# Attention products in two row halves of TensorE, with masks, maxima and values regrouped

## The diff under test

Each pair of heads h and h + 1 now shares one column of the query and key stacks: the even head in partitions 0 to 63, the odd head in 64 to 127. A stack has three slots instead of four (high by high, high by low, low by high), and two rows for the maxima against rows of -1. A product of a head uses only its row half (50 partitions for scores, 48 for maxima), and products of the two halves are issued one after the other into different banks. The diagonal mask is added by two 64-column products in the same row half instead of one of 128 columns. Two cells (items) that lie in neighbouring banks and have the same widths are issued interleaved and reduced by one VectorE instruction. The split of the maxima moves to GpSimd, the copy of the transposed rows to ScalarE, and the transpose has 32 columns instead of 128. TensorE takes two units at a time: their scores and cells first, then the values of both.

```diff
+HALF = P // 2
+PAIRS_G = G // 2
+KMAX = 3 * HD
+KSCORE = KMAX + 2
+Q_STACK, K_STACK = (0, 0, 1), (0, 1, 0)
-KMAX = P - 2
-KSCORE = P
...
+        two = y % BANKS % 2 == 0 and y % BANKS + 1 < BANKS and CELLS[y][0] == "chunk"
+        two = two and CELLS[y][:3] == CELLS[y + 1][:3] and widths(y) == widths(y + 1)
+        ops.append((y, y + 1) if two else (y,))
...
-        q_st = [sb(f"q{k}", [KSCORE, G, S], F32R) for k in range(2)]
-        k_st = [sb(f"k{k}", [KSCORE, G, S], F32R) for k in range(2)]
+        q_st = [sb(f"q{k}", [P, PAIRS_G, S], F32R) for k in range(2)]
+        k_st = [sb(f"k{k}", [P, PAIRS_G, S], F32R) for k in range(2)]
...
-            for stack, halves in ((q_st[k], (q_hi, q_hi, q_lo, q_lo)), (k_st[k], (k_hi, k_lo, k_hi, k_lo))):
-                for slot, dram in enumerate(halves):
-                    sp.dma_start(stack[slot * HD:(slot + 1) * HD, :, cols].bitcast(F32),
-                                 dram[rows, cols].rearrange("(h r) n -> r h n", r=HD)).then_inc(landed[k][c], 16)
+            for stack, parts, slots in ((q_st[k], (q_hi, q_lo), Q_STACK), (k_st[k], (k_hi, k_lo), K_STACK)):
+                for a in range(2):
+                    for slot, part_n in enumerate(slots):
+                        first = a * HALF + slot * HD
+                        sp.dma_start(stack[first:first + HD, :, cols].bitcast(F32),
+                                     parts[part_n][rows, cols].rearrange("(p a r) n -> a r p n", a=2, r=HD)[a]).then_inc(landed[k][c], 16)
...
+            def split(n, j, very_first=False):
+                nth = n * TILES_B + (TILES_B - j)
+                wait_apart(pool, max_ready, nth, passed_pool)
+                if not very_first:
+                    wait_apart(pool, cell_psum, n * NI + (ROWS[j] + 1 - NI), passed_pool)
+                pool.tensor_copy(max_h[:], row_max[:].rearrange("p h i -> p (h i)")).then_inc(max_high, 1)
+                pool.wait_ge(max_high, nth)
+                pool.tensor_tensor(max_s[:, j, 1], row_max[:].rearrange("p h i -> p (h i)"), max_h[:].bitcast(F32),
+                                   ALU.subtract).then_inc(max_split, 1)
+                pool.tensor_copy(max_s[:, j, 0], max_h[:].bitcast(F32)).then_inc(max_split, 1)
...
+            def turned(n, j):
+                act.wait_ge(rows_saved, n * (16 * TILES_B) + 16 * (TILES_B - j))
+                act.wait_ge(cell_psum, n * NI + (ROWS[j] + 1))
+                act.activation(max_rows[:, j], ps_m[0:P // TILES_B, ROWS[j] % BANKS, 0:P], ACT.Copy).then_inc(rows_ready, 1)
...
+                    dve.wait_ge(cell_psum, n * NI + y + many)
+                    if len(set(widths(y))) == 1 and len(segments) == 2:
+                        h, i, _, width = segments[0]
+                        ins = dve.tensor_reduce(
+                            part[:, j, i * G:(i + 1) * G, c].rearrange("p (s a) -> p a s", s=2)[:, h:h + many],
+                            ps_m[:, bank:bank + many].rearrange("p a (s n) -> p a s n", n=width), AX_X, ALU.max)
                     else:
...
                         for h, i, first, width in segments:
-                            ins = dve.tensor_reduce(part[:, j, h, i, c:c + 1], ps_m[y % BANKS][:, first:first + width], AX_X, ALU.max)
-                        ins.then_inc(item_done, 1)
+                            r = i * G + h
+                            ins = dve.tensor_reduce(part[:, j, r:r + (many - 1) * apart + 1:apart, c],
+                                                    ps_m[:, bank:bank + many, first:first + width], AX_X, ALU.max)
+                    ins.then_inc(reduced, 1)
...
-                    dve.tensor_scalar(max_h[:], row, -1.0, None, ALU.mult).then_inc(max_step, 1)
-                    dve.wait_ge(max_step, steps + 2)
-                    dve.tensor_copy(neg_max[:, j, 0], max_h[:].bitcast(F32)).then_inc(max_step, 1)
-                    dve.scalar_tensor_tensor(out=neg_max[:, j, 1], in0=row, scalar=-1.0, in1=max_h[:].bitcast(F32),
-                                             op0=ALU.mult, op1=ALU.subtract).then_inc(max_step, 1)
...
-                for h in (2 * half, 2 * half + 1):
-                    ins = pe.matmul(ps_s[half][:, h % 2, first:], k_st[k][:, h, kb * P:(kb + 1) * P],
-                                    q_st[k][:, h, j * TILE + first:(j + 1) * TILE], start=True, stop=True)
+                for a in range(2):
+                    stack = slice(a * HALF, a * HALF + KSCORE)
+                    ins = pe.matmul(ps_s[half][:, a, first:], k_st[k][stack, half, kb * P:(kb + 1) * P],
+                                    q_st[k][stack, half, j * TILE + first:(j + 1) * TILE], start=True, stop=True)
...
+                for nth in range(len(segments)):
+                    last = nth == len(segments) - 1
+                    for y in cells:
+                        h, i, first, width = CELLS[y][3][nth]
+                        query, stack = (j * BLOCKS + i) * P, slice(h % 2 * HALF, h % 2 * HALF + KMAX)
+                        ins = pe.matmul(ps_m[:, y % BANKS, first:first + width], q_st[k][stack, h // 2, query:query + P],
+                                        k_st[k][stack, h // 2, c * TILE:c * TILE + width], start=True, stop=c < j)
+                        if c < j and last:
+                            ins.then_inc(cell_psum, 1)
+                    for part_n in range(2 if c == j else 0):
+                        for y in cells:
+                            h, i, first, width = CELLS[y][3][nth]
+                            a, rows = h % 2, slice(h % 2 * HALF, h % 2 * HALF + HALF)
+                            keys = first + width - P + part_n * HALF
+                            picked = pick[rows, a, HALF:3 * HALF] if part_n == 0 else pick[rows, a, 0:2 * HALF]
+                            ins = pe.matmul(ps_m[:, y % BANKS, keys:keys + HALF], picked, low[rows, a],
+                                            start=False, stop=part_n == 1)
...
-                for u in range(NU):
-                    for piece in range(3):
-                        if piece == 2:
-                            times_v(n, k, pair, u)
-                        elif u + AHEAD < NU:
-                            scores(n, k, u + AHEAD, piece)
...
+                for u in range(0, NU, 2):
+                    scored(u, 0)
+                    scored(u, 1)
+                    ops(u, 0)
+                    ops(u, 1)
+                    scored(u + 1, 0)
+                    ops(u + 1, 0)
+                    scored(u + 1, 1)
+                    ops(u + 1, 1)
+                    times_v(n, k, pair, u)
+                    times_v(n, k, pair, u + 1)
```

More of the change, by code:

```diff
@@ L378, with max_cells @@
 BANKS = 3
-KMAX = P - 2
-KSCORE = P
-def max_items():
-    items = []
+def max_cells():
+    cells = []
     for j in reversed(range(TILES_B)):
[L389 to L395, removed]
+        cells += [("chunk", j, j, [(h, 3, 0, 4 * P)]) for h in range(G)]
+        cells += [("chunk", j, j, [(h, 2, 0, 3 * P), (h, 0, 3 * P, P)]) for h in range(G)]
+        for h in range(2):
+            pair = [(h, 1, 0, 2 * P), (h + 2, 1, 2 * P, 2 * P)]
+            cells += [("chunk", j, j, [x]) for x in pair] if (j, h) == (0, 1) else [("chunk", j, j, pair)]
@@ L396, in max_items @@
         for c in reversed(range(j)):
-            items += [("chunk", j, c, [(h, i, 0, TILE)]) for i in range(BLOCKS) for h in range(G)]
+            cells += [("chunk", j, c, [(h, i, 0, TILE)]) for i in range(BLOCKS) for h in range(G)]
     for j in range(TILES_B):
[L399 to L407, removed]
@@ L408 @@
-LAST_CHUNK = {max(y for y, x in enumerate(ITEMS) if x[0] == "chunk" and x[1] == j): j for j in range(TILES_B)}
-assert NI % BANKS == 0
-RECIPROCALS = 20
[L413 to L423, removed]
+        last = max(y for y, x in enumerate(cells) if x[0] == "chunk" and x[1] == j)
@@ new lines, in max_cells, with widths, max_ops @@
+        cells.insert(min(last + 1 + LATER, len(cells)), ("rows", j))
+    return cells
+CELLS = max_cells()
+NI = len(CELLS)
+assert NI % BANKS == 0 and NU % 2 == 0
+def widths(y):
+    return [x[3] for x in CELLS[y][3]]
+def max_ops():
+    ops, y = [], 0
+    while y < NI:
+        two = y % BANKS % 2 == 0 and y % BANKS + 1 < BANKS and CELLS[y][0] == "chunk"
+        two = two and CELLS[y][:3] == CELLS[y + 1][:3] and widths(y) == widths(y + 1)
+        ops.append((y, y + 1) if two else (y,))
+        y += len(ops[-1])
+    return ops
@@ new lines, with op_plan, vector_time @@
+OPS = max_ops()
+LAST_CHUNK = {max(o for o, x in enumerate(OPS) if CELLS[x[0]][0] == "chunk" and CELLS[x[0]][1] == j): j for j in range(TILES_B)}
+ROWS = {j: CELLS.index(("rows", j)) for j in range(TILES_B)}
+EARLY = next(o + 1 for o, x in enumerate(OPS) if x[0] >= ROWS[TILES_B - 1] + EXTRA)
+REDUCED = [sum(CELLS[x[0]][0] == "chunk" for x in OPS[:o + 1]) for o, cells in enumerate(OPS) for _ in cells]
+REDUCTIONS = REDUCED[-1]
+RECIPROCALS = 20
+def op_plan():
```

(201 more changed lines are left out.)

63 lines of the change are left out of this document (26 added, 37 removed).

## The computation

```python
q = (x @ wq + bq).reshape(B, S, H, hd).transpose(0, 2, 1, 3)
k = (x @ wk + bk).reshape(B, S, H, hd).transpose(0, 2, 1, 3)
v = (x @ wv + bv).reshape(B, S, H, hd).transpose(0, 2, 1, 3)
scores = jnp.einsum('bhqd,bhkd->bhqk', q, k) / jnp.sqrt(jnp.float32(hd))
scores = jnp.where(causal[None, None, :, :], scores, neg)
attn = jax.nn.softmax(scores, axis=-1)
out = jnp.einsum('bhqk,bhkd->bhqd', attn, v)
```

## Baseline

| what | value |
|---|---|
| time, median of 2 runs (lowest to highest) | 3530.55 us (3527.61 to 3533.49) |
| span of the profiled execution | 3529.3 us |
| mean granted TensorE clock | 0.966 |
| TensorE products busy | 3294.7 us (93%) |
| TensorE weight loads busy | 2223.8 us (63%) |
| VectorE busy | 2595.7 us (74%) |
| ScalarE busy | 1502.1 us (43%) |
| GpSimd busy | 507.1 us (14%) |

### Its profile

How to read it: one execution, slowest core, us unless ns; L and a number is a source line. 1 busy time by engine, 2 the same in 40 slices (tenths; PEclk the granted TensorE clock), 3 DMA queues, 4 the chain that set the end, 5 groups by cost and what they waited for, 6 DMA issues and landing times. The chain is left out here.

```text
span 3529.3 us, 60870 instructions
## 1 busy us (share of the span) xinstructions
PE 3294.7 (93%) x19008; PEld 2223.8 (63%) x19008; DVE 2595.7 (74%) x5407; ACT 1502.1 (43%) x1911; POOL 507.1 (14%) x485
## 2 busy tenths in 40 slices
PE   6868999999999999999999999869999999999999
PEld 5644554554555555555555555458888888888888
DVE  7866776776777767777777777277777777777776
ACT  2312555555555555555555565622322222222221
POOL 5660100000010100000001000142111111111110
PEclk9976999999999999999999999989999999999999
DMA  5895322313322331331232231120000010010100
GB/s 188 290 242 78 52 45 49 61 30 56 55 42 43 54 66 33 55 55 35 51 55 44 47 50 40 36 72 25 25 31 26 28 40 25 25 31 25 38 12 13
DMA packets 190208, 200.26 MB, mean 57 GB/s; under 512 B 27952, under 2 KB 127664, under 8 KB 189872
## 3 DMA queue, kind: packets, MB, share of 16 engines
q1 hardware_dynamic: 189872, 196.06, 25.2%
HBM read 126.76 MB, written 69.21 MB: 56 GB/s over the span
## 5 line engine op out<-in xcount | busy, mean ns | idle before, releaser
L729 DVE TENSOR_REDUCE at_part<-at_psm 128x1 f32<-128x512 f32 (+2 forms) x1936 | 1242.5, 682 | 416.9 <-PE at_psm L784 295.3
L673 ACT ACTIVATE at_probs<-at_pss 128x1024 f32<-128x1024 f32 (+3 forms) x1280 | 1100.8, 896 | 915.5 <-PE at_pss L766 912.4
L784 PE MATMUL at_psm<-at_k,at_q 126*128 126x512 f32 (+3 forms) x2560 | 956.5, 421 | 35.2 <-DMA at_k<-k_lo 25.9
L766 PE MATMUL at_pss<-at_q,at_k 128*128 128x512 f32 (+3 forms) x2560 | 768.4, 386 | 74.4 <-DMA at_q<-m_all 50.9
L784 PEld LDWEIGHTS at_psm<-at_k,at_q 126*128 126x128 f32 x2560 | 486.2, 197 | 538.4 <-DVE at_part L729 385.6
L804 PE MATMUL at_pso<-at_probs,at_v 128*32 128x512 f32 (+3 forms) x5120 | 608.0, 547 | 0.1
L766 PEld LDWEIGHTS at_pss<-at_q,at_k 128*128 128x128 f32 x2560 | 459.7, 195 | 177.7 <-issue 67.8
L1031 ACT ACTIVATE fe_silu<-fe_psg 128x512 f32<-128x512 f32 x256 | 153.1, 598 | 896.2 <-PE fe_psu L1254 895.9
L664 POOL TENSOR_SCALAR_AFFINE_SELECT at_probs<-at_probs 128x512 f32<-128x512 f32 x256 | 163.2, 637 | 1857.7 <-ACT at_probs L673 1857.7
L1254 PE MATMUL fe_psg<-fe_x2s,fe_w_ex 128*128 128x512 f32 x1536 | 406.3, 399 | 20.9 <-DVE fe_h_f L1141 11.5
L1254 PE MATMUL fe_psu<-fe_x2s,fe_w_ex 128*128 128x512 f32 x1536 | 402.3, 396 | 0.0
(11 more groups left out here) (118 smaller groups left out, 1782.0 us busy)
## 6 DMA issues: line engine op xcount, KB each, us to landing
v_all<-pr_v SPq DMA_DIRECT2D x64, 256.0 KB, 4.2
at_q<-q_hi SPq DMA_DIRECT2D x128, 128.0 KB, 3.8
at_q<-q_lo SPq DMA_DIRECT2D x128, 128.0 KB, 4.9
at_k<-k_hi SPq DMA_DIRECT2D x128, 128.0 KB, 5.8
at_k<-k_lo SPq DMA_DIRECT2D x128, 128.0 KB, 6.2
at_v<-v_all SPq DMA_DIRECT2D x64, 256.0 KB, 3.9
pr_x<-in_L_attn_x_dram SPq DMA_DIRECT2D x16, 512.0 KB, 4.3
q_hi<-pr_qk_h SPq DMA_DIRECT2D x16, 512.0 KB, 2.8
```

The costliest lines, as they stand in the source:

```text
L673: act.activation(probs[u % RING][:, 2 * half:2 * half + 2, first:], ps_s[half][:, :, first:], ACT.Exp, scale=HD ** -0.5).then_inc(exp_read ...
L729: dve.tensor_reduce(part[:, j, h:h + len(segments), i, c], ps_m[y % BANKS][:, first:first + len(segments) * width].rearrange("p (a n) -> p ...
L766: ins = pe.matmul(ps_s[half][:, h % 2, first:], k_st[k][:, h, kb * P:(kb + 1) * P], q_st[k][:, h, j * TILE + first:(j + 1) * TILE], start= ...
L784: ins = pe.matmul(ps_m[y % BANKS][:, first:first + width], q_st[k][0:KMAX, h, query:query + P], k_st[k][0:KMAX, h, c * TILE:c * TILE + wid ...
```

## Forecast, written ahead of the run

VectorE was taken to bound the attention stage: a floor of about 86 us a group plus 14 us starving, about 101 us, 24.5 us less, times 16 groups: 390 us off, so 3140 us, range 3010 to 3360.

## Timing with the edit

Slower: a run takes 14.2% more time than it did.

The changed kernel takes 4024.01 us (4019.0 to 4029.02, two runs) against 3530.55 us before: a ratio of 1.142, 95% interval 1.133 to 1.151, slower by 493 us. All of it lies ahead of the feed-forward stage: that stage's first gate product starts at 2810.4 us instead of 2313.7, 497 us later, and the span is 498 us longer. The first score products start at 312.1 and 313.5 us, so the loss is in the attention stage.

What follows compares the result with a forecast made beforehand.

Steps and rivals of the forecast that it cites:

- TensorE set the pace before: Attention stage of the old kernel: TensorE runs through nearly all of a 3.06 us unit, VectorE's reductions take 2.48 us.
- products in the two row halves overlap: Attention stage: with full overlap of pairs, scores and maxima fall from 2.07 to about 1.0 us a unit.
- the path moves to VectorE: Attention stage: VectorE becomes the bound, with a floor of about 86 us a group instead of about 94 busy.
- VectorE starves 0.7 us in every two units: Values of two units block TensorE about 2 us, three banks hold at most 1.85 us: 14 us a group.
- the clock stays as it was: TensorE's granted clock in the attention stage: the main sum names no change in it and gives no size.
- The other side: Attention stage: half-filled rows and waiting halve TensorE's clock, about 137 us a group, near 3715 us; chance of slower 0.08.
- TensorE needs about 2.0 us a unit: Attention stage: scores and maxima at about 1.0 us, one shape change serving two units, leave TensorE about 2.0 us.
- The joint reduction of two cells: VectorE in the attention stage: one reduction for two cells saves roughly 0.09 us on about 50 pairs, 4 us a group.

## Looking back

### Why the prediction was wrong

**The main cause.** The change lost 493 us because of two parts of it: its score and maxima products fill 50 and 48 of the 64 rows of a row half and leave the rest unused, which lowers the granted clock, and the values of two units run in one block, which leaves VectorE and ScalarE without work. With the unused rows filled (zeros in the queries against -1 in the keys) and the values of each unit back by themselves, all else kept, the kernel took 3461.8 us against 3528.7 for the kernel before: the loss was gone. Either edit alone gave back about half (3767.9 us with the rows filled, 3781.1 with the values of each unit alone). Both together gave back 562 us, 63 more than the sum of the two, so each loss hid part of the other.

**How the two act.** The granted clock in the middle of the attention stage fell from 0.97 to 0.70, TensorE alternating between its two levels, 1.2 and 2.4 GHz. Two products of one shape took 0.50 us at the full level and 0.80 us at the low one. Filling the unused rows alone, which changes no sum and no order, lifted the clock to 0.85. In the kernel before, taking part of the filling away (80 and 82 rows instead of 126 and 128) lowered it from 0.98 to 0.85 between 1400 and 1800 us and cost 139 us, with TensorE busy 384 of 400 us. The grouped values are the other part: in one case their 16 products took 3.64 us at the low level, and VectorE had nothing to reduce for 3.13 us; at the full level another such block took 1.92 us. This part does not work through the clock alone: with the values of each unit by themselves VectorE was busy 234.77 us between 1400 and 1800 us instead of 223.67, at a clock of 0.70 against 0.73. The waits have a part in the clock as well: with VectorE reducing half of each cell and the rows untouched, the clock rose to 0.81 and the kernel took 3542.2 us. So the loss also passes through VectorE's reductions; that run leaves out half of the maxima's work and is no repair.

The Trainium skill, page "TensorE: Matmul & The Clock Gate", section "Part 1: The HAM clock gate", says that the clock has these two levels and follows how busy the engine has lately been. The levels agree with this trace (0.50 and 1.00); "busy" as the trace records it does not settle it, since from 1380 to 1392 us of the changed kernel products ran without a recorded gap at 0.50, and filling unused rows raised the clock.

**Steps of the prediction, one by one.**

- That TensorE set the pace before: right. It was busy 381.09 of 400 us, and a lower clock at once made that kernel longer.
- That products in the two row halves overlap: right. Two products of 512 columns take 0.50 us at the full level in two halves, and took 0.73 us one behind the other before; with rows filled and values alone, four took 0.73 us.
- That the path moves to VectorE, with a floor of 86 us a group: the size was right (219.70 of 400 us busy, at 156.9 us a group, is 86.2 us), but VectorE did not set the pace by its work: it was busy 55% of the stretch. It and TensorE waited for each other in turn, TensorE's weight loads 90.3 of the 400 us for its reductions.
- That VectorE starves 0.7 us in every two units: this is one step that failed. A group of 156.9 us less 86.2 of work leaves 70.7 us idle, 3.5 us for each of the 20 pairs of units. The sum took blocks of values at the full clock, about 2 us, and let three full banks cover 1.85 us of them. In the trace one block took 3.64 us, VectorE had 1.23 us of work left when it began, and behind it scores came before the next maxima.
- That the clock stays as it was: the other failed step, left unsaid in the sum. The runs showed a mean of 0.70 instead of 0.97, and 256 us back from filling the rows alone. The other side, named at 3715 us by way of half-filled rows and waits at a low clock, was given a chance of 0.08. It was the right mechanism with too small a size. It counted 137 us a group for TensorE's own work at half clock; measured was 132 us of work a group (336.38 of 400) at the clock of 0.70, plus 25 us of waits that it did not count. The kernel before pads 64 rows of use to 126, a sign that the sum should have priced.
- That TensorE needs about 2.0 us a unit, 80 us a group, at full clock: too low for the form that could be measured. At clock 0.95, with rows filled and values alone, it was busy 338.09 of 400 us, 101 us a group of 119.4; the kernel before showed 119.6 of 125.5. That form changes the tile shape twice as often as the sum assumed, and its products come in short bursts, where the start of each counts (0.50 us for two, 0.73 for four); how much each adds was not tried. The prediction's own figures did not agree here: the other side counted 65 us of products and some 7 of shape changes, 72 in place of 80.

**What was not in the way.** The joint reduction of two cells saved about half of what was estimated: undoing it on top of the two edits, and the interleaving of the cells' products with it, raised VectorE's busy time of the whole run from 2485.1 to 2513.2 us, 1.8 us a group where 4 was counted, and cost 39 us. In the trace, the two mask products of 64 columns kept TensorE busy 33.8 of 400 us, one of 128 columns 44.6 of 400, about 13 and 14 us a group. The split on GpSimd and the row copy on ScalarE were not tried alone; each of their instructions took 0.20 to 0.26 us.

**What stays open.** Even with rows filled and values alone the kernel took 3461.8 us, 1.9% below the kernel before in one run each and far from the 3140 us predicted. Its TensorE is busy 85% of the stretch, VectorE 72%, ScalarE 59%; from 1000 to 1800 us TensorE's weight loads wait 153.4 us for reductions and 132.7 us for exponentials, so the three engines hold each other up through a few banks. Which bank or which order would free them was not tried. Nor is the share of the clock alone known, since every run changed its waits too. How many filled rows are enough, and why the clock stayed low through stretches without a recorded gap, are open too.

The Trainium skill, page "TensorEngine Tiling (Array Packing)", section "PSUM Bottleneck", warns that tiling speeds TensorE up but not the emptying of PSUM. A run here agrees in kind: halving the columns that VectorE reads, and nothing else, gave 3542.2 us where the change took 4024.01, though the clock rose with it, from 0.70 to 0.81.

### What to carry to other kernels

When a change makes products smaller, look at the granted clock as a term of the sum, not as a side risk: here rows that held zeros and looked like waste were part of what kept it up, and taking them away was a change to price. Where three engines share a few PSUM banks, a longer block of work on one of them empties the others for its length less what the banks hold; price the block at the clock that the changed kernel may get. Run repairs alone and together: here each alone gave back about half (256 and 243 us), and the two 562. When the two give more than their sum, each fault was hiding part of the other, and a repair tried alone is undervalued.

### What was not expected of the hardware

Rows that add nothing to a sum (zeros in one operand) raised the granted clock: 0.70 to 0.85 with 62 and 64 rows instead of 48 and 50 in each row half, and 0.97 against 0.94 and 0.98 against 0.85 in two stretches of the kernel before, with 126 and 128 rows instead of 80 and 82. In the changed kernel TensorE ran products without a recorded gap for 12 us at the low level and was not given the high one.
